# Layer 0's adapter product in plain fp32, one for each k tile, without splits

### What does this kernel compute?

```python
def _L0_cond_ref(x, weight, adapter_ids):
    w = weight[adapter_ids]
    return jnp.einsum('bsi,boi->bso', x, w)
...
    gate_logits = jnp.einsum('bsd,ed->bse', x, gate_w)
    weights, selected = jax.lax.top_k(gate_logits, K)
    weights = jax.nn.softmax(weights.astype(jnp.float32), axis=2).astype(x.dtype)
    result = jnp.einsum('bsd,od->bso', x, base_w) + base_b
    ...
    result = result + SCALING * lora_out
    return result
...
    x = x + _L0_ffn_ref(_L0_cond_ref(x, L0_cond_weight, itok_B_3_7), ...)
    x = x + _L1_ffn_ref(_L1_cond_ref(x, ...), ...)
```

### Which lines change?

Each adapter product is now four fp32 products on the loaded data, and nothing of the adapter or of x transposed is split. The adapter has three raw buffers (the third is new), so two sets of split buffers go; a buffer is loaded again once its product is done. The first adapter is loaded in two halves with a semaphore each, and x transposed of slice 0 is loaded ahead of the angle inputs. The third adapter is loaded without a wait. The diff, cut to its core:

```diff
...
-        w_raw = [keep["raw"], sb("w_raw1", [128, KT, D])[:, :, :]]
+        w_raw = [keep["raw"], sb("w_raw1", [128, KT, D])[:, :, :], sb("w_raw2", [128, KT, D])[:, :, :]]
...
-        w_hi, w_lo = [[sb(name, [128, KT, D], F32R)[:, :, :], second]
-                      for name, second in zip(("w_hi", "w_lo"), borrowed(KT * D, D))]
-        xT_hi, xT_lo = [[sb(name, [128, KT, 128], F32R)[:, :, :], second]
-                        for name, second in zip(("xT_hi", "xT_lo"), borrowed(2 * KT * D, 128))]
-        yT_hi, yT_lo = borrowed(2 * KT * D + KT * 128, 128)
+        yT_hi, yT_lo = borrowed(KT * D, 128)
...
-        xT_raw = sb("xT_raw", [128, 2, KT, 128])
+        xT_raw = sb("xT_raw", [128, 3, KT, 128])
...
+        s_w0 = [sem("l0_w0_front"), sem("l0_w0_back")]
...
+            def load_w(b):
                 a = sp.value_load(ids[0:1, bass.ds(b, 1)], min_val=0, max_val=7)
-                sp.dma_start(w_raw[slot],
-                             t["loraT"][bass.ds(a, 1)].rearrange("o (k p) n -> p (o k) n", p=128)).then_inc(s_w[slot], 16)
-                sp.dma_start(xT_raw[:, slot, :, :],
-                             t["xT"][bass.ds(b, 1)].rearrange("o (k p) n -> p (o k) n", p=128)).then_inc(s_w[slot], 16)
+                sp.dma_start(w_raw[b % 3],
+                             t["loraT"][bass.ds(a, 1)].rearrange("o (k p) n -> p (o k) n", p=128)).then_inc(s_w[b % 3], 16)
+                sp.dma_start(xT_raw[:, b % 3, :, :],
+                             t["xT"][bass.ds(b, 1)].rearrange("o (k p) n -> p (o k) n", p=128)).then_inc(s_w[b % 3], 16)
...
+            sp.dma_start(xT_raw[:, 0, :, :], t["xT"][0:1].rearrange("o (k p) n -> p (o k) n", p=128)).then_inc(s_w[0], 16)
...
-            load_w(0, 0)
+            first = sp.value_load(ids[0:1, 0:1], min_val=0, max_val=7)
+            sp.dma_start(w_raw[0][:, 0:HK2], t["loraT"][bass.ds(first, 1), 0:D // 2].rearrange("o (k p) n -> p (o k) n", p=128)).then_inc(s_w0[0], 16)
+            sp.dma_start(w_raw[0][:, HK2:KT], t["loraT"][bass.ds(first, 1), D // 2:D].rearrange("o (k p) n -> p (o k) n", p=128)).then_inc(s_w0[1], 16)
             sp.dma_start(ident[:, :], t["ident"]).then_inc(s_const, 16)
             sp.dma_start(lg_raw[:, :, :], t["lgT"].rearrange("(k p) n -> p k n", p=128)).then_inc(s_low_w, 16)
-            load_w(1, 1)
+            load_w(1)
...
             load_wg(0, 0)
+            load_w(2)
             load_x(1, 1)
             load_wg(1, 1)
...
-            def next_w(b, slot):
-                wait_alone(sp, s_tick_sp, (s_blo, 2 * b - 2), (s_bpl, b - 1))
-                load_w(b, slot)
+            def next_w(b):
+                if b > 2:
+                    wait_alone(sp, s_tick_sp, (s_y, b - 2))
+                load_w(b)
...
-            next_w(2, 0)
-            next_w(3, 1)
+            next_w(3)
             for n in range(2, B - 2):
-                next_w(n + 2, n % 2)
+                next_w(n + 2)
...
-            sp.wait_ge(s_blo, 2 * B - 2)
-            sp.wait_ge(s_bpl, B - 1)
+            sp.wait_ge(s_y, B - 1)
...
-            def split_adapter(n, slot):
-                pool.wait_ge(s_bhi, 3 * n + 3)
-                G.tensor_tensor(w_lo[slot][:, HK2:KT, :], w_raw[slot][:, HK2:KT], w_hi[slot][:, HK2:KT, :].bitcast(F32),
-                                ALU.subtract).then_inc(s_bpl, 1)
...
-                if n < B - 2:
-                    split_adapter(n + 2, slot)
...
-            def split_adapter(n, slot):
-                dve.wait_ge(s_bhi, 3 * n + 1)
-                V.tensor_tensor(w_lo[slot][:, 0:HK2, :], w_raw[slot][:, 0:HK2], w_hi[slot][:, 0:HK2, :].bitcast(F32),
-                                ALU.subtract).then_inc(s_blo, 1)
-                dve.wait_ge(s_bhi, 3 * n + 2)
-                V.tensor_tensor(xT_lo[slot], xT_raw[:, slot], xT_hi[slot].bitcast(F32), ALU.subtract).then_inc(s_blo, 1)
...
-                if n < B - 2:
-                    split_adapter(n + 2, slot)
...
-            def split_adapter(n, slot):
-                act.wait_ge(s_w[slot], (n // 2) * 32 + 32)
-                A.activation(w_hi[slot][:, 0:HK2, :], w_raw[slot][:, 0:HK2], ACT.Copy).then_inc(s_bhi, 1)
-                A.activation(xT_hi[slot], xT_raw[:, slot], ACT.Copy).then_inc(s_bhi, 1)
-                A.activation(w_hi[slot][:, HK2:KT, :], w_raw[slot][:, HK2:KT], ACT.Copy).then_inc(s_bhi, 1)
...
-                if n < B - 2:
-                    split_adapter(n + 2, slot)
...
-            def adapter(n, slot):
-                pe.wait_ge(s_blo, 2 * n + 2)
-                pe.wait_ge(s_bpl, n + 1)
-                product(p_y[:, :], [((xT_hi[slot][:, k], xT_lo[slot][:, k]), (w_hi[slot][:, k], w_lo[slot][:, k]))
-                                    for k in range(KT)]).then_inc(s_y, 1)
+            def adapter(n):
+                if n > 0:
+                    pe.wait_ge(s_w[n % 3], (n // 3) * 32 + 32 - (16 if n % 3 == 0 else 0))
+                for k in range(KT):
+                    if n == 0 and k % HK2 == 0:
+                        pe.wait_ge(s_w[0], 16)
+                        pe.wait_ge(s_w0[k // HK2], 16)
+                    mm = PE.matmul(p_y[:, :], xT_raw[:, n % 3, k], w_raw[n % 3][:, k], start=(k == 0), stop=(k == KT - 1))
+                mm.then_inc(s_y, 1)
...
-                    adapter(n + 1, 1 - slot)
+                    adapter(n + 1)
...
```

More of the change, by code:

```diff
@@ L171, in layer0 @@
         s_bias = sem("l0_bias")
-        s_w = [sem("l0_w0"), sem("l0_w1")]
+        s_w = [sem("l0_w0"), sem("l0_w1"), sem("l0_w2")]
+        s_w0 = [sem("l0_w0_front"), sem("l0_w0_back")]
         s_x = [sem("l0_x0"), sem("l0_x1")]
@@ L179, in layer0 @@
         s_whi, s_wlo = sem("l0_whi"), sem("l0_wlo")
-        s_bhi, s_blo = sem("l0_bhi"), sem("l0_blo")
-        s_bpl = sem("l0_bpl")
         s_xb = sem("l0_xb")
@@ L208, in rows @@
                 return a.rearrange("(o n) -> o n", o=1).to_broadcast([128, n])
-            def load_w(b, slot):
+            def load_w(b):
                 a = sp.value_load(ids[0:1, bass.ds(b, 1)], min_val=0, max_val=7)
-                sp.dma_start(w_raw[slot],
-                             t["loraT"][bass.ds(a, 1)].rearrange("o (k p) n -> p (o k) n", p=128)).then_inc(s_w[slot], 16)
-                sp.dma_start(xT_raw[:, slot, :, :],
-                             t["xT"][bass.ds(b, 1)].rearrange("o (k p) n -> p (o k) n", p=128)).then_inc(s_w[slot], 16)
+                sp.dma_start(w_raw[b % 3],
+                             t["loraT"][bass.ds(a, 1)].rearrange("o (k p) n -> p (o k) n", p=128)).then_inc(s_w[b % 3], 16)
+                sp.dma_start(xT_raw[:, b % 3, :, :],
+                             t["xT"][bass.ds(b, 1)].rearrange("o (k p) n -> p (o k) n", p=128)).then_inc(s_w[b % 3], 16)
             def load_x(b, slot):
@@ L302, in step @@
                                 ALU.subtract).then_inc(s_ws, 1)
-            split_adapter(0, 0)
-            split_adapter(1, 1)
             pool.wait_ge(s_trig, 2)
@@ L580, in step @@
                     x1_turn(n - 1)
-            adapter(0, 0)
+            adapter(0)
             pe.wait_ge(s_const, 96)
```

### What did one profiled run look like?

The page is one execution under the profiler, slowest core; times in us unless marked ns, Lnnn a source line. Parts: engine busy times, 40 slices in busy tenths (PEclk is TensorE's granted clock), DMA queues, the critical chain, the costliest instruction groups (busy, mean ns, idle before and its releaser), DMA issues. The chain is left out here.

```text
span 1333.0 us, 32818 instructions
## 1 busy us (share of the span) xinstructions
PE 1261.0 (95%) x7416; PEld 1101.3 (83%) x7416; DVE 922.0 (69%) x2281; ACT 690.6 (52%) x1912; POOL 580.6 (44%) x616
## 2 busy tenths in 40 slices
PE   4886999999999999999999999999999999999798
PEld 3775888888888888888888888888888888888686
DVE  6873777776777777777777777677767777677365
ACT  5442555555555555555555555555555555555221
POOL 2542444444444444444444444444444444444100
PEclk9897999999999999999999999999999999999899
DMA  7753433334333433334334433333334333433111
GB/s 256 240 200 127 107 84 99 103 102 105 105 107 108 97 97 101 100 100 107 105 105 108 106 87 103 97 104 106 105 105 108 105 96 98 97 105 78 55 40 40
DMA packets 112794, 143.30 MB, mean 108 GB/s; under 512 B 31347, under 2 KB 77308, under 8 KB 112772
## 3 DMA queue, kind: packets, MB, share of 16 engines
q1 hardware_dynamic: 110468, 136.76, 36.9%
q10 hardware_dynamic: 2304, 6.29, 1.2%
HBM read 134.43 MB, written 8.53 MB: 107 GB/s over the span
## 5 line engine op out<-in xcount | busy, mean ns | idle before, releaser
L885 ACT ACTIVATE P<-P,nb,rstd 128x640 f32<-128x640 f32 x256 | 235.2, 920 | 337.8 <-DVE nb L975 330.6
L969 DVE CUSTOM_DVE_ANT_0 P<-bank,mask 128x640 f32<-128x640 f32 x256 | 210.7, 823 | 121.4 <-PE bank L790 111.7
L876 ACT ACTIVATE pT_hi<-bank 128x512 fp32r<-128x512 f32 x320 | 179.3, 612 | 158.4 <-PE bank L807 158.4
L1060 POOL TENSOR_TENSOR oT_lo<-oT,oT_hi 128x512 fp32r<-128x512 f32 x64 | 83.0, 1297 | 408.1 <-ACT oT_hi L880 408.1
L951 DVE TENSOR_TENSOR pT_lo<-bank,pT_hi 128x512 fp32r<-128x512 f32 x320 | 201.5, 675 | 1.3 <-ACT pT_hi L876 1.3
L807 PEld LDWEIGHTS bank<-ident,P 128*128 128x128 f32 x1280 | 146.4, 140 | 60.3 <-ACT P L885 43.0
L807 PE MATMUL bank<-ident,P 128*128 128x128 f32 x1280 | 174.4, 275 | 18.8 <-ACT P L885 18.3
L762 PE MATMUL b_q<-wg_hi,xT 128*128 (+1 forms) x512 | 139.0, 393 | 0.0
L814 PE MATMUL b_o<-pT_hi,v_hi 128*128 128x512 f32 x320 | 137.2, 429 | 1.6 <-DVE pT_lo L951 1.6
L814 PE MATMUL b_o<-pT_lo,v_hi 128*128 128x512 f32 x320 | 126.4, 395 | 0.0
L814 PE MATMUL b_o<-pT_hi,v_lo 128*128 128x512 f32 x320 | 126.1, 394 | 0.0
(11 more groups left out here) (205 smaller groups left out, 2674.7 us busy)
## 6 DMA issues: line engine op xcount, KB each, us to landing
xT<-x1T_dram SPq DMA_DIRECT2D x64, 512.0 KB, 4.0
raw<-in_kv SPq DMA_DIRECT2D x1024, 32.0 KB, 1.8
wg_raw<-in_wg SPq DMA_DIRECT2D x71, 320.0 KB, 3.0
bc<-rden_dram SPq DMA_DIRECT2D x64, 256.0 KB, 3.3
mask<-mask_dram SPq DMA_DIRECT2D x64, 160.0 KB, 3.2
raw<-in_loraT SPq DMA_DIRECT2D x4, 1024.0 KB, 5.7
w_raw<-in_loraT SPq DMA_DIRECT2D x4, 1024.0 KB, 6.5
x1T_dram<-base_raw ACTq DMA_DIRECT2D x8, 512.0 KB, 3.1
```

Of the source, the lines that this page charges most:

```text
L876: A.activation(pT_hi[:, k % NPT], bank[(k % 4) // 2][:, 512 * (k % 2):512 * (k % 2) + 512], ACT.Copy).then_inc(s_pth, 1)
L885: A.activation(P[:, h], P[:, h], ACT.Exp, bias=nb[:, h:h + 1], scale=rstd[:, par, h:h + 1], accum_out=den[:, h:h + 1]).then_inc(s_ex, 1)
L969: V.tensor_tensor_reduce(out=halves(P[:, h]), in0=bank[h % 2][:, :].rearrange("p (t n) -> p t n", t=2)[:, :, 0:NKEY // 2], in1=halves(mask ...
L1060: G.tensor_tensor(oT_lo[:, :], oT[:, :], oT_hi[:, :].bitcast(F32), ALU.subtract).then_inc(s_ol, 1)
```

### How long did it take before?

| | us |
|---|---|
| median of 3 runs | 1329.78 |
| the profiled execution's own time | 1334.84 |
| its span in the profile | 1333.0 |
| TensorE busy in the span | 1261.0 (95%) |
| VectorE busy | 922.0 (69%) |
| ScalarE busy | 690.6 (52%) |
| GpSimd busy | 580.6 (44%) |
| start of layer 0's first adapter product on TensorE | 15.08 |
| start of attention's first product on TensorE | 111.87 |

### Faster or slower?

The kernel now needs 0.72% less time.

The changed kernel takes 1321.09 us, median of 4 runs (1319.14 to 1323.10), beside 1330.62 us before (1328.03 to 1333.34). The ratio is 0.9928, 95% interval 0.9903 to 0.9954, so 6 to 13 us are saved.

What follows compares the result with a forecast made beforehand. TensorE's slice sequence and one wait inside it were to set layer 0's end; steps of 8.56 - 2.84 + 3.5 = 9.2 us make six 55.3 instead of 66.05 us, saving 10.7 us. Forecast 1320 us, range 1314 to 1328.

Steps and rivals of the forecast that it cites:

- the fp32 product at 3.5 us a slice: Layer 0, adapter product: four plain fp32 products taken at 3.5 us a slice, in place of twelve products of 2.84 us.
- the step at 9.2 us: Layer 0, TensorE's step for one slice: 8.56 - 2.84 + 3.5 = 9.2 us after the change.
- six steps at 55.3 us: Layer 0, from the turn of slice 1 to that of slice 7: 55.3 us, where it was 66.05 us.
- The other estimate: Adapter product in layer 0: 16 passes at a twelfth of 2.84 us, 3.8 us a slice, with 8.9 us saved.
- The waits for lowT_lo: TensorE in layer 0: idle stretches of 2.31 us in alternate steps, and slow products behind them (about 12.6 us a step), go.
- one wait in the steps: Layer 0: TensorE's sequence and one wait inside it, 2.31 us for lowT_lo on VectorE, set the end.
- The saving: Layer 0, six steps from the turn of slice 1 to that of slice 7: 10.7 us saved from 66.05 us.
- The earlier first product: Start of layer 0: saves nothing, since the first turn waits for the norm weights at 22.04 us whatever the adapter does.
- Step 0: First step of layer 0: may lose a microsecond, as its fp32 product runs after a longer idle time.
- Attention was to start earlier: Attention, after layer 0's steps: untouched and should only start earlier; no separate size given.

### Why was the prediction right, and where its reasons were not?

A step here is TensorE's work on one slice, from the turn (transpose) of its y to the next turn. A split makes the high and low parts that an fp32r product needs; lowT_lo is the low part of the gated low-rank product, which VectorE subtracts and TensorE waits for.

The traces place the gain in layer 0: attention starts 7.1 us earlier, and the interval of the measured 9.5 us (6 to 13) holds that. Before, a step of TensorE's work took 8.56 us, while VectorE needed more, some 9.4 us, as the run shows in which only GpSimd's start was moved behind VectorE (steps of 9.3 to 9.4 us, VectorE busy 9.89 of 10 us): splitting the next adapters was part of its step, and GpSimd's own split subtract, 2.5 us long, held VectorE up. TensorE then sat idle for 2.3 us in every other step, and its products after that ran slow; once, for 1.17 us, the adapter product waited for its own split on GpSimd. Of the 66.05 us from the turn of slice 1 to that of slice 7, 14.7 us were lost so. This is the main cause, and the number that shows it: with nothing split, and in place of the fp32 product twelve fp32r products on constants, as long as before (the adapter's own product of slices 2 to 7 is left out), these six steps took 51.52 us, 14.5 us less. The fp32 product, 3.43 us instead of 2.84 us a slice, gives 3.8 us of it back, and the change ends at 55.34 us.

The parts don't add up, though. With all splits put back beside the fp32 product, with the third buffer and the earlier loads, the six steps took 55.35 us: in a step of 9.2 us VectorE had done the splits in time (busy 8.64 of 10 us). So taking the splits away ends the waits, and so does the fp32 product once its loads come in time; the changed kernel has both. Whether the fp32 product does it by its length or by not reading the splits wasn't tested apart. The third buffer and the earlier loads did nothing for the changed kernel (55.78 us without them) and moved the time of the kernel by no measurable amount when they were added alone (ratio 0.9986, 0.9967 to 1.0006). They matter where splits are kept: there the fp32 product with two buffers took 60.04 us, and ScalarE sat idle about 2 us and more for the next adapter before a split.

Point by point:

- The prediction took the fp32 product at 3.5 us a slice, and it measured 3.43 us; the step at 9.2 us, measured 9.22 us on average; six steps at 55.3 us, measured 55.34 us. This sum carries the forecast of 1320 us, and 1321.09 us was measured. The 3.5 us was chosen, not worked out: the nearest row, a product of 64 columns, only bounded it by 9.4 us. That it came so close is in part luck.
- The other estimate was 3.8 us, 16 passes at a twelfth of the fp32r products' 2.84 us. It was a tenth too high: 3.43 us are 16 times 0.214 us, a little less than that twelfth (0.237 us). The four passes for each product of true FP32 are from the Trainium skill's page FP8 and Floating Point Precision (section TensorE Precision Notes); the measured time fits them, and the trace doesn't show the passes one by one.
- The waits for lowT_lo were to go, and went. The reason given, that lowT_lo stands behind two subtractions in VectorE's order, was only half of it. By themselves those subtractions take 1.21 and 0.69 us; the wait came since the second took 2.84 us in four of eight slices, when GpSimd's subtract had started first; three of these lie in the six steps and each made one of the waits (in the first, the other subtract took 2.36 us too). With one wait added to the kernel before, so that GpSimd starts after VectorE, all eight took 0.68 or 0.69 us, the six steps fell to 58.69 us and the ratio was 0.9939 (0.9918 to 0.9961), although nothing was taken off any engine. That is 7.4 us of the 14.5 us that taking the splits away gives.
- The prediction named one wait in the steps. It left out the 1.17 us for the adapter's own split; the step of slice 1, which has both waits, took 15.21 us and not 12.6. The saving was taken from the whole 66.05 us, so the sum doesn't suffer.
- The earlier first product was to save nothing, and saved nothing: it starts at 8.09 instead of 15.08 us, and the first turn still waits for the norm weights. That turn came 0.69 us later, not at the same time; over the nine traces in which it waits for them it varies from 20.27 to 22.73 us, with the early loads in the upper part of that (21.96 to 22.73), so the new order may have part in it.
- Step 0 was to lose about a microsecond, and lost 1.1 (9.40 to 10.51 us). Its fp32 product took 4.76 us behind 8.32 us of idle time, the twelve fp32r products before 4.03 us behind 2.35 us. The reason given, the longer idle time, isn't borne out: with the splits put back and GpSimd behind VectorE the idle time was 8.82 us, the same product took 3.99 us and step 0 9.39 us.
- Attention was to start earlier by what the six steps save; the last step had no term. This missed by 1.8 us: turn 7 comes 8.91 us earlier, attention's first product 7.10 us. In step 7 both kernels wait 1.46 us for the low part of y; after the change the products behind that wait ran slow (low output and base products 4.92 us against 3.52 us before).

In the two profiled executions the time from attention's first product on is 1216.5 us after the change and 1221.1 us before, though the instructions are the same. The other eight traces, with the splits and without, have 1217.2 to 1218.3 us, the kernel with the loads alone 1218.1. So these 4.6 us aren't the change's: the trace of before, an execution 4.2 us over the median, stands apart. What made it slower there stays open.

### What carries over to other kernels?

When one engine waits for a second at a regular place, look at what the third one does at that moment: an instruction four times as long as its sister, with the same shape, was held up, and here one wait that reorders the two gave half of what taking the work away gave (7.4 of 14.5 us). A change that frees one engine and lengthens the work of another should be priced per step on both, since the longer step may by itself give the slack that the freed engine wanted. And put a part back alone before it is called the cause; where buffers tie the parts together, give the experiment its own buffer, or it measures the tie.

### What did the runs show of the hardware?

- A VectorE subtract of 128x512 took 2.84 us instead of 0.68 us when a GpSimd subtract of 128x1024 had started 0.2 us ahead of it, and a VectorE cast of 128x3 took 1.86 us instead of 0.17 us, ending 0.03 us after GpSimd's subtract. VectorE's lowT_lo, which reads PSUM for one operand, ran in 0.28 us beside the same GpSimd subtract. The Trainium skill's page SBUF — State Buffer (section Who interferes with whom) says that the two engines share a port pair as an exclusive lock, that a VectorE instruction with two SBUF inputs takes part in it, and that issue order decides who blocks. The rows of the two subtracts and of lowT_lo agree; the cast has one SBUF input, and no run here shows why it was held up.
- A plain fp32 matrix product of 128x512 leaves two records in the profile, and its weight load two as well; the eight of a slice start 0.43 us apart and give the 3.43 us:

```profile
L512 PE MATMUL p_y<-w_raw,xT_raw x40: 592/592/1061, 23.6 to 82.8; 128*128 128x512 f32 x40
```

- The same wait of about 1.46 us in step 7 was followed by slow products in three of ten traces, and by products at full speed in the others. The windows of the changed kernel show the granted clock on both sides of it (window and its length in us; busy us of TensorE, its weight loads, VectorE, ScalarE and GpSimd; granted clock, where 1.00 is the upper level, 2.4 GHz, and 0.83 a mix with the lower, 1.2 GHz; share and GB/s of DMA):

```profile
80.00:90.00 10.00, 9.29 (x45) 6.40 (x43) 5.27 (x16) 3.90 (x9) 2.00 (x2) 1.00 0.47 159
90.00:100.00 10.00, 8.16 (x35) 6.39 (x35) 4.50 (x17) 1.75 (x5) 2.83 (x2) 0.83 0.49 155
```
